# Three placement tables of a decoder layer's scan units: other places for units, spreads of B and decay rows

**Profile.** How to read it: one execution, slowest core, us unless ns; L and a number is a source line. 1 busy time by engine, 2 the same in 40 slices (tenths; PEclk the granted TensorE clock), 3 DMA queues, 4 the chain that set the end, 5 groups by cost and what they waited for, 6 DMA issues and landing times.

```text
span 1002.6 us, 11740 instructions
## 1 busy us (share of the span) xinstructions
PE 821.2 (82%) x4066; PEld 452.8 (45%) x4066; DVE 794.2 (79%) x953; ACT 592.1 (59%) x865; POOL 478.7 (48%) x283
## 2 busy tenths in 40 slices
PE   5777887565788989896978888995987799998798
PEld 1334555232553435464543334663454245564344
DVE  5868974897878887878797995868778997957874
ACT  3877879983376855444447765534265786533443
POOL 0546965785445515463436544364406664553010
PEclk8787997758898999997989999988898899999699
DMA  8676678767526536666526555574606665764000
GB/s 291 231 226 201 172 228 246 216 174 196 123 57 151 114 85 134 161 137 152 113 55 148 127 131 108 121 176 96 162 14 126 135 143 132 185 145 81 0 12 32
DMA packets 54814, 138.79 MB, mean 138 GB/s; under 512 B 7682, under 2 KB 8066, under 8 KB 54756
## 3 DMA queue, kind: packets, MB, share of 16 engines
q0 software_dynamic: 16128, 58.73, 31.0%
q1 hardware_dynamic: 38628, 79.32, 25.1%
HBM read 74.96 MB, written 4.35 MB: 79 GB/s over the span
## 4 chain that ended last, share of the span: by engine, by line
PE 36%; DVE 25%; ACT 12%; issue 11%; DMA 11%; POOL 4%; SPq 0%; DVEq 0%; POOLq 0%; ACTq 0%
PE bank L754 13%; DMA ACC<-W 8%; DVE W L1738 8%; PE bank L967 7%; DVE PB L1727 5%; PE bank L984 3%; PE bank L783 3%; PE bank L802 3%; POOL W L1580 2%; DVE U L1696 2%; ACT DEC L1203 2%; PE bank L839 2%; DVE BST L1673 1%; DVE ARENA L1771 1%; PE bank L861 1%
## 5 line engine op out<-in xcount | busy, mean ns | idle before, releaser
L1580 POOL TENSOR_TENSOR W<-W,CROW 128x1024 f32<-128x1024 f32 x128 | 319.2, 2494 | 255.9 <-DVE W L1738 196.2
L1738 DVE TENSOR_TENSOR_SCAN W<-DEC,PB 128x1024 f32<-128x1024 f32 x125 | 285.7, 2286 | 13.9 <-issue 8.1
L1727 DVE TENSOR_TENSOR PB<-DU,PB 128x1024 f32<-128x1024 f32 x128 | 156.5, 1223 | 43.0 <-PE PB L923 39.2
L1203 ACT ACTIVATE DEC<-DT,ACOL 128x511 f32<-128x511 f32 x250 | 159.8, 711 | 32.6 <-DVE W L1738 31.5
L1593 POOL DMA_DIRECT2D ACC<-W x112 | 98.3, 878 | 160.8 <-DMA ACC<-W 142.8
L967 PE MATMUL bank<-W,ARENA 128*128 128x512 fp8e4 x512 | 128.3, 396 | 0.0
L923 PE MATMUL PB<-BC,ID 96*128 96x512 bf16 x128 | 51.1, 431 | 58.3 <-DVE W L1738 57.1
L1163 ACT ACTIVATE ARENA<-bank 128x512 f32<-128x512 f32 x56 | 32.5, 591 | 81.5 <-PE bank L754 49.6
L1303 ACT ACTIVATE ARENA<-bank,SDQ 128x512 f32<-128x512 f32 x64 | 43.7, 686 | 57.8 <-PE bank L967 57.7
L967 PEld LDWEIGHTS bank<-W,ARENA 128*128 128x128 bf16 x512 | 46.3, 100 | 66.6 <-issue 24.3
L1883 DVE SCALAR_TENSOR_TENSOR ARENA<-bank,SDQ,ARENA 128x512 f32<-128x512 f32 x64 | 46.8, 740 | 26.6 <-PE bank L967 12.8
(11 more groups left out here) (172 smaller groups left out, 1346.4 us busy)
## 6 DMA issues: line engine op xcount, KB each, us to landing
ACC<-W POOLq DMA_DIRECT2D x112, 512.0 KB, 4.7
CROW<-c_rows SPq DMA_DIRECT2D x128, 256.0 KB, 3.6
W<-in_wffn SPq DMA_DIRECT2D x27, 512.0 KB, 7.0
X<-in_wffn SPq DMA_DIRECT2D x21, 512.0 KB, 6.3
X<-in_x SPq DMA_DIRECT2D x7, 1024.0 KB, 7.6
out_dram<-X SPq DMA_DIRECT2D x16, 256.0 KB, 2.3
X<-in_ctxT SPq DMA_DIRECT2D x4, 512.0 KB, 5.0
ARENA<-in_x SPq DMA_DIRECT2D x1, 1024.0 KB, 6.5
```

The source lines that it names most:

```text
L1203: last = act.activation(to[:, i, 1:], DT[:, e, 1:], ACT.Exp, scale=ACOL[:, e, n:n + 1])
L1580: pool.tensor_tensor(w, w, CROW[u % 2][:, :].unsqueeze(1).broadcast_to([P, 2, L]), ALU.mult)\
L1727: dve.tensor_tensor(into, du, rows, ALU.mult).then_inc(dbu_done.sem, 1)
L1738: dve.tensor_tensor_scan(flat(W[u % 4]), flat(decay_of(u)), flat(PB[:, u % 2:u % 2 + 2, :]), 0.0, ALU.mult, ALU.add).then_inc(scan_done.se ...
```

**Starting point.**

- median of 3 runs (lowest, highest): 1004.57 us (1003.72, 1007.94)
- profiled execution: its own time / its span: 1004.48 us / 1002.6 us
- PE, PEld busy: 821.2 us, 452.8 us
- DVE, ACT, POOL busy: 794.2 us, 592.1 us, 478.7 us
- mean granted TensorE clock: 0.9 of full speed

**Reference program.**

```python
dt = softplus(dt + dt_proj_b)                     # (4, 512 channels, 512 positions)
A = -exp(A_log)                                   # (512 channels, 16 states)
def step(state, inp):
    d, b, c, u = inp
    dA = exp(d[..., None] * A)                    # the decay
    state = state * dA + (d * u)[..., None] * b[:, None, :]
    y = einsum('bdn,bn->bd', state, c)
...
y = y + D[None, :, None] * x
y = y * silu(z)                                   # z: the layernormed stream after attention
x = x + swapaxes(y, 1, 2)
```

**Modification.** The three tables get other counts at the same points; no function changes, and neither does the order of units or any wait in the code. The sums per step of `STEP_UNITS` go from 32, 32, 33, 29, 2 to 32, 33, 32, 30, 1: the last step (`'t'`) holds one unit fewer, and within the steps units, spreads and decays stand some places earlier or later. Counts that run past the 128th unit are dropped, so `STEP_SPREADS` has one real entry at `'t'` before and none after. The diff, cut to one of the middle steps of units and the ends of the tables:

```diff
 STEP_UNITS = [
...
-     (('f', 3, 2), 0), (('f', 3, 3), 2), (('s', 0), 0), (('s', 1), 2), (('a', 1, 0), 0), (('a', 1, 1), 0),
-     (('a', 1, 2), 1), (('a', 1, 3), 0), (('a', 1, 4), 2), (('a', 1, 5), 0), (('a', 1, 6), 1),
-     (('a', 2, 0), 1), (('a', 2, 1), 0), (('a', 2, 2), 1), (('a', 2, 3), 0), (('a', 2, 4), 2),
-     (('a', 2, 5), 0), (('a', 2, 6), 1), (('a', 3, 0), 0), (('a', 3, 1), 1), (('a', 3, 2), 0),
-     (('a', 3, 3), 0), (('a', 3, 4), 0), (('a', 3, 5), 0), (('a', 3, 6), 0)],
...
+     (('f', 3, 2), 0), (('f', 3, 3), 2), (('s', 0), 0), (('s', 1), 2), (('a', 1, 0), 0), (('a', 1, 1), 1),
+     (('a', 1, 2), 0), (('a', 1, 3), 0), (('a', 1, 4), 2), (('a', 1, 5), 0), (('a', 1, 6), 2),
+     (('a', 2, 0), 0), (('a', 2, 1), 1), (('a', 2, 2), 1), (('a', 2, 3), 0), (('a', 2, 4), 0),
+     (('a', 2, 5), 0), (('a', 2, 6), 2), (('a', 3, 0), 0), (('a', 3, 1), 0), (('a', 3, 2), 1),
+     (('a', 3, 3), 0), (('a', 3, 4), 1), (('a', 3, 5), 0), (('a', 3, 6), 0)],
...
-    [(('t', 0), 1), (('t', 1), 1), (('t', 2), 0), (('t', 3), 0)],
+    [(('t', 0), 1), (('t', 1), 0), (('t', 2), 0), (('t', 3), 0)],
 ]
 STEP_DECAYS = [
...
-    [(('t', 0), 0), (('t', 1), 0), (('t', 2), 1)],
+    [(('t', 0), 0), (('t', 1), 0), (('t', 2), 0)],
 ]
 STEP_SPREADS = [
...
-    [(('t', 0), 1), (('t', 1), 0), (('t', 2), 0), (('t', 3), 1)],
+    [(('t', 0), 0), (('t', 1), 0), (('t', 2), 0), (('t', 3), 0)],
 ]
```

**Effect.** New time over old: 0.9889, so faster.

The kernel after the change takes 994.57 us (median of 4 runs, 992.76 to 995.95), the kernel before beside it 1004.95 us. The ratio is 0.9889 with a 95% interval of 0.9866 to 0.9912: 10.4 us less. The profiled execution took 995.87 us, its span is 994.1 us.

What follows compares the result with a forecast made beforehand. The prediction took no single engine as the bound, but a chain hopping between PE, DVE, ACT and the DMAs. It summed 1004.6 - 2.5 (last row's end) - 6 (meetings inside the steps) = 996 us, range 983 to 1006 us.

Steps and rivals of the forecast that it cites:

- the last row's end: End of last row: last unit's product and scan, moved ahead of the head norm, stop delaying the first residual; 2.5 us less.
- the meetings inside the steps: Inside the steps: PE, DVE and ACT waits total 128 us, at most some 40 on the chain; 6 us net saved, a guess.
- No engine bounds the kernel, the change can only win or lose idle time: Whole kernel: chain hops between PE (36%), DVE (25%), ACT and DMAs; work stays, only idle time on that chain can change.
- packed spreads make PE's 57.1 us of waits before spreads grow by a third, 1012 us: Inside the steps: PE meets unfinished scans more, about 19 us, half reaching the end; slower by over 0.5% had chance 0.17.

**Why the prediction was right in the sum and wrong in its terms.**

The prediction was 996 us with a range of 983 to 1006 us, and 994.57 us was measured. That the sum came within 1.5 us is luck: of its two terms, 2.5 us for the last row's end and a guess of 6 us for the meetings inside the steps, the first brought nothing that could be measured, and the second stands for the whole 10.4 us.

**What made the kernel faster.** The new places in the step of batch row 1 (the one that runs the rest of row 0 with the front and attention of row 1), and nothing else that could be resolved: with that step's new entries alone in the old tables the kernel took 997.2 us against 1005.33 us, 8.1 us of the 10.4; with all the other new entries and that step's old ones 1004.86 us, 0.5 us. About half of it comes from the step's front and feed-forward loop (those entries alone: 1001.52 us against 1005.71 us, ratio 0.9964), half from its attention (alone: 1001.47 us, ratio 0.9957). From the step's last add of the mixer to the last result of its loop, called the loop stage here, the old tables need 118.1 us and the new ones 110.4 us. What fell there is the time that PE needs for the same matmuls, from 104.3 to 96.2 us; PE's idle time is 13.8 and 14.2 us. Its mean granted clock was 0.92 to 0.94 of full speed in that stage with the old tables, and 1.00, which is the 2.4 GHz level throughout, with the new entries of front and loop, in all three kernels that have them. DVE is busy 98.8 and 98.2 us of the stage, so it idles 19.3 and 12.2 us. In the attention behind it, 81.4 us before and 77.5 us after, it is the other way round: the clock hardly moved (0.92 and 0.91), and PE's idle time fell from 16.1 to 9.4 us.

**"No engine bounds the kernel, the change can only win or lose idle time": right for the whole span and for the attention, wrong for the loop stage.** Instructions are 11740 in both, and DVE's busy time rose by 3.3 us over the whole span. But the step took the matmuls' own time as fixed. In the loop stage PE's idle time stayed, and 8.1 us of its busy time went, since its clock no longer fell after its waits.

**"The last unit, moved ahead of the last head norm, takes 2.5 us off the end": wrong, and the step that failed.** Moving that unit alone left the time at 1005.37 against 1005.33 us (ratio 0.9996, 0.9976 to 1.0017). The prediction read DVE's timeline and saw the first residual held up by a scan until 917.26 us. It did not ask what the last of the four residuals waits for: PE's output projection ran without a gap until 923.16 us and the fourth residual began at 923.20 us, released by PE. With the unit moved, the first residual came 1.9 us after the head norm instead of 4.1 us, the fourth 9.6 us after it instead of 10.0 us, and the last row's gate 11.2 us instead of 11.6 us.

**"The meetings inside the steps bring 6 us net": right in direction, undersized, and argued from the wrong rows.** The term stood for the whole gain, 10.4 us. The prediction took the whole span's sums of waits, PE's 57.1 us before spreads first. That sum did not fall: it is 58.8 us after. DVE's wait for spreads fell by 18.0 us, from 39.2 to 21.2 us, but most of that, 17.5 to 7.3 us, lies in row 0's part (from 60 to 212 us), and the two kernels meet again at 273 us; new entries outside step 1 bring nothing. The Trainium skill, page "Perfetto Trace Analysis", section "Optimization Strategy", says to look for the gaps of the engine in question within the regime in question, and to ask which semaphore it waits for there. This trace agrees: the sums over the whole span pointed to PE's 57.1 us, which stayed, and only the stretches of step 1 showed the 7.7 and 3.9 us.

**The rival, "packed spreads make PE's 57.1 us of waits before spreads grow by a third, 1012 us": did not come.** They grew by 1.7 us.

**How far the mechanism is shown.** In the loop most of it comes with the places of units and decays: with only these of the step at their new places the loop stage fell to 112.4 us. With two spreads alone moved away from PE's waits of 2.40 and 2.28 us the kernel took 1005.81 against 1003.94 us, though the stage fell to 116.0 us: PE then waited 3.64 us for a head norm that stands on DVE behind the same unit. With that unit a point earlier and one more spread earlier as well, four entries in all, the loop stage fell to 113.4 us, 4.7 of its 7.7 us, and the kernel to a ratio of 0.9974. The other 3 us of the stage are not traced to single entries. In the attention it is shown that the new entries bring the gain and that units and decays without the spreads bring none there (81.1 against 81.4 us, one trace each). That it works through one unit which fills DVE's idle time and leaves the head norm one unit earlier is argued only: moving that unit alone shortened the attention to 78.3 us in the trace, but the time stayed (ratio 1.0002, 0.9976 to 1.0028).

That the loop's gain comes with the clock rests on the traces alone. In all eleven of them (before, after and the nine experiments) the loop stage is PE's busy time plus 13.5 to 15.1 us, while that busy time for the same matmuls goes from 96.2 to 104.5 us. One trace has the stage's old entries at a higher clock, that of the kernel with all new entries but this step's: at 0.95 to 1.00 the stage took 114.8 us, 3.3 us less than before, with PE busy 3.8 us less. So some 3 of the 7.7 us can come with the clock without a new order in the stage. That the new order brings the rest by keeping the clock up is argued: no run changes the clock by itself. A shorter stage is also not yet a shorter program, since that kernel gained only 0.5 us (ratio 0.9989, 0.9972 to 1.0006). Why the four moved entries lost most of their lead in the next step, whose tables were the old ones, is open.

**What to carry to other kernels.**

When in-order engines meet at many points, cut the trace at the same marks before and after and compare stretches, with PE's busy and idle time apart, since the same matmuls can take a different time; a whole-span sum of one wait says little, since a wait in front of an instruction passes on to the next one when that instruction is moved. Before a late operation is priced on the engine that shows it, look at what the last consumer in that stage waits for. Tables of places work as a set: four entries gave most of a stage's gain, but little of the program's, while a whole half of a step gave some 4 us.

**What the runs showed of the hardware that was not expected.**

Waits of PE of nearly the same length had different ends. In the kernel before, eight matmuls of L967 after two waits, of 2.40 and 0.63 us, took 3.59 us; sixteen of L984 took 5.31 us after a wait of 2.28 us, and 3.63 us elsewhere in the same loop. In the kernel with four entries of the loop moved, where L943 is the line of the first, those eight took 3.15 us after a wait of 2.42 us (timeline of PE: start us, us, instruction, idle before and its releaser):

```profile
311.61 0.60 PE L936 MATMUL bank<-BROW,RT 32*128 32x512 bf16 x2 [2.42 <-DVE ARENA L1859]
312.14 3.15 PE L943 MATMUL bank<-W,ARENA 128*128 128x512 fp8e4 x8
```

In the kernel after (same view) they took 1.90 us after one of 2.38 us, and again after one of 2.30 us:

```profile
311.65 0.39 PE L960 MATMUL bank<-BROW,RT 32*128 32x512 bf16 x2 [2.38 <-DVE ARENA L1883]
311.97 1.90 PE L967 MATMUL bank<-W,ARENA 128*128 128x512 fp8e4 x8
...
331.86 0.39 PE L960 MATMUL bank<-BROW,RT 32*128 32x512 bf16 x2 [2.30 <-DVE X L1921]
332.18 1.90 PE L967 MATMUL bank<-W,ARENA 128*128 128x512 fp8e4 x8
```

So a wait can cost its own length or some 1.3 to 1.7 us more, and between 2.28 and 2.42 us its length does not tell which. The Trainium skill, page "TensorE: Matmul & The Clock Gate", Part 1, has two levels of the array's clock, 1.2 and 2.4 GHz. The trace agrees: the same eight matmuls take 3.59 us at the lower level (granted clock 0.50 from 316.51 to 320.64 us in the kernel before) and 1.90 us at the upper (1.00 from 311.65 to 313.80 us in the kernel after).
